# One PSUM bank instead of two for attention products, seven for the rest, and no copy of FFN results

**Profile.** One profiled execution on the slowest core, in us unless ns is written; L12 is line 12 of the kernel. 1 busy time (PEld: TensorE's weight loads), 2 busy tenths in 40 slices (PEclk: granted clock), 3 DMA queues, 4 the chain that ended last, 5 costly groups with the idle time before them and its releaser, 6 DMA issues.

```text
span 923.4 us, 13756 instructions
## 1 busy us (share of the span) xinstructions
PE 892.0 (97%) x4856; PEld 451.7 (49%) x4856; DVE 646.8 (70%) x1488; ACT 466.8 (51%) x923; POOL 231.1 (25%) x379
## 2 busy tenths in 40 slices
PE   5999999999999999999999999999999999999996
PEld 3444444445554654446544474445544465334745
DVE  4469997688867767687798685667887666662431
ACT  2345655564555165555664427564664537656221
POOL 3634332101332132232242122210231122111302
PEclk9999999999999999999999999999999999999998
DMA  8995214011210002672134101340220001000000
GB/s 239 326 277 182 59 52 138 18 35 55 63 35 1 1 25 73 196 232 77 33 101 149 35 13 35 105 136 2 65 86 2 2 1 47 1 2 1 12 11 23
DMA packets 72698, 68.05 MB, mean 74 GB/s; under 512 B 9011, under 2 KB 72115, under 8 KB 72627
## 3 DMA queue, kind: packets, MB, share of 16 engines
q1 hardware_dynamic: 72086, 66.65, 23.4%
q10 hardware_dynamic: 544, 0.52, 0.2%
HBM read 37.40 MB, written 29.36 MB: 72 GB/s over the span
## 4 chain that ended last, share of the span: by engine, by line
PE 89%; DVE 4%; ACT 2%; issue 2%; DMA 1%; SPq 1%; POOL 1%; POOLq 0%; DVEq 0%; ACTq 0%
PE psum_X L1413 24%; PE psum_V L1380 14%; PE psum_X L1330 13%; PE psum_X L1360 12%; PE psum_X L1427 12%; PE psum_X L1393 3%; PE psum_X L1285 3%; DVE row_max L1097 2%; PE psum_X L1336 2%; PE psum_X L1253 2%; ACT probs L1021 1%; DMA wug<-w_up_t 1%; PE psum_X L1301 1%; PE psum_X L1263 1%; PE psum_X L1288 1%
## 5 line engine op out<-in xcount | busy, mean ns | idle before, releaser
L1021 ACT ACTIVATE probs<-psum_X 128x512 f32<-128x512 f32 (+1 forms) x608 | 315.7, 576 | 207.7 <-PE psum_X L1360 197.8
L1413 PE MATMUL psum_X<-late,wug 128*128 128x512 f32 x512 | 249.4, 597 | 2.1 <-ACT late L1035 1.2
L1330 PE MATMUL psum_X<-k_stack,q_stack 96*128 96x512 bf16 (+3 forms) x768 | 208.4, 327 | 2.2 <-ACT probs L1021 1.2
L1360 PE MATMUL psum_X<-q_stack,k_stack 99*128 99x512 bf16 (+3 forms) x768 | 202.5, 326 | 1.6 <-ACT probs L1021 0.8
L1097 DVE TENSOR_REDUCE row_max<-psum_X 128x1 f32<-128x512 f32 (+3 forms) x224 | 137.6, 661 | 31.7 <-PE psum_X L1336 28.0
L927 POOL TENSOR_SCALAR_AFFINE_SELECT probs<-probs 128x512 f32<-128x512 f32 x128 | 83.2, 654 | 278.8 <-ACT probs L1021 278.6
L1100 DVE TENSOR_REDUCE row_max<-psum_X 128x1 f32<-128x512 f32 x192 | 125.4, 681 | 36.9 <-PE psum_X L1330 36.4
L1380 PE MATMUL psum_V<-probs,v_ones 128*32 128x512 f32 (+3 forms) x1536 | 143.8, 492 | 2.4 <-POOL probs L927 1.1
L1103 DVE CUSTOM_DVE_ANT_0 psum_X<-psum_X,mask 128x384 f32<-128x384 f32 (+1 forms) x192 | 116.0, 645 | 31.9 <-PE psum_X L1330 31.0
L1413 PEld LDWEIGHTS psum_X<-late,wug 128*128 128x128 f32 x512 | 92.6, 190 | 71.2 <-issue 54.3
L1427 PE MATMUL psum_X<-wd,hT 128*128 128x256 f32 x512 | 126.2, 380 | 0.9 <-DVE hT L1219 0.9
(11 more groups left out here) (92 smaller groups left out, 668.5 us busy)
## 6 DMA issues: line engine op xcount, KB each, us to landing
k_stack<-k_scratch SPq DMA_DIRECT2D x30, 384.0 KB, 4.4
q_stack<-q_scratch SPq DMA_DIRECT2D x24, 384.0 KB, 4.7
q_scratch<-parts SPq DMA_DIRECT2D x16, 384.0 KB, 3.1
k_scratch<-parts SPq DMA_DIRECT2D x16, 384.0 KB, 3.0
xr<-x SPq DMA_DIRECT2D x8, 512.0 KB, 3.8
q_scratch<-parts SPq DMA_DIRECT2D x16, 256.0 KB, 3.1
k_scratch<-parts SPq DMA_DIRECT2D x16, 256.0 KB, 3.2
out<-xr SPq DMA_DIRECT2D x16, 256.0 KB, 2.1
```

What stands on the lines that cost most here:

```text
L1021: nc.scalar.activation(probs[:, slot, h:h + heads, columns], scores, ACT.Exp, scale=DH ** -0.5)\
L1330: last = nc.tensor.matmul(dst[:, keys * i:keys * (i + 1)], q_stack[0:KS, a, head + i, P * qt - CH * a:P * (qt + 1) - CH * a], k_stack[0:KS ...
L1360: last = nc.tensor.matmul(dst[:, width * i:width * (i + 1)], k_stack[0:KM, head + i, P * kt:P * (kt + 1)], q_stack[0:KM, a, head + i, colu ...
L1413: last = nc.tensor.matmul(psum[bank][:], wug[:, c, j0:j0 + P], x2T[:, c, :], start=(c == 0), stop=(c == DT - 1))
```

**Old kernel.**

- median of 3 runs: 927.23 us (925.04 to 927.34)
- the profiled execution: 925.15 us, span 923.4 us
- TensorE busy (PE): 892.0 us, 97% of the span
- VectorE busy (DVE): 646.8 us, 70%
- ScalarE busy (ACT): 466.8 us, 51%
- GpSimd busy (POOL): 231.1 us, 25%
- granted TensorE clock: 0.997

**Computes.**

```python
def layernorm(x):
    return (x - mean(x)) / sqrt(var(x) + 1e-5)

# attention: 16 heads of 16, keys and values from a latent of 64, causal
x1 = layernorm(x)
q = x1 @ W_DQ.T @ W_UQ.T
c = x1 @ W_DKV.T
k, v = c @ W_UK.T, c @ W_UV.T
attn = softmax(mask(q @ k.T / 4))              # by head, 1024 x 1024
x = x + layernorm((attn @ v) @ W_O.T + b_O)

# FFN: 256 -> 2 x 1024 -> 256, with Hadamard transforms (the kernel folds them into the weights)
h = fwht(layernorm(x) * SU_ug) / 64
h = silu(h @ W_gate.T * (s_gate * 64)) * (h @ W_up.T * (s_up * 64))
h = fwht(h * SU_dp) / 64
x = x + layernorm(h @ W_down.T * (Wscale_dp * 64))
```

**Modification.** Seven banks are X and one is V. The products of a quad now wait for the transposition of the quad just before it, where they waited for the one two before. `dn copy` is gone: the sums and the norm read `dn` in its bank, the norm writes to `ffn_raw` and gives the bank back, and it is the norm that waits for the addition before. The windows that give due times, and two of the scheduler's slacks, have other numbers too, so the order of steps on every engine is laid out anew.

```diff
-BANKS = 6
+BANKS, COLLECTORS = 7, 1
@@ (windows: those of project, scores, context and ffn, and AT_ENDS, change alike)
-    "context": [(0.173, 0.576), (0.677, 1.250)],
-    "ffn": [(0.402, 0.939), (1.052, 1.430)],
+    "context": [(0.038, 0.587), (0.582, 1.155)],
+    "ffn": [(0.397, 0.939), (1.052, 1.412)],
-SLACK = {"PE": 22.0, "ACT": 256.0, "DVE": 33.0, "Pool": 410.0, "SP": 922.0, "FFN": 60000.0}
+SLACK = {"PE": 22.0, "ACT": 256.0, "DVE": 20.0, "Pool": 512.0, "SP": 922.0, "FFN": 60000.0}
@@ follows, pv
-        n = QUADS * a + rest[2] - 2
+        n = QUADS * a + rest[2] - COLLECTORS
@@ follows
-    if kind == "dn copy":
-        other = [("add", b, a, rest[2] - 1)] if rest[2] else [] if first else [("add",) + before + (TC // 2 - 1,)]
-        return [("dn",) + rest + (DN_PARTS - 1,)] + other
     if kind == "dn sums":
-        return [("dn copy",) + rest]
+        return [("dn",) + rest + (DN_PARTS - 1,)]
     if kind == "out norm":
-        return [("lnf root",) + rest]
+        other = [("add", b, a, rest[2] - 1)] if rest[2] else [] if first else [("add",) + before + (TC // 2 - 1,)]
+        return [("lnf root",) + rest] + other
@@ accumulator
-            return f"V{n % 2}", n // 2
+            return f"V{n % COLLECTORS}", n // COLLECTORS
@@ gpsimd, add
-                    pool.wait_ge(ffn_ready, turn[("out norm",) + rest_] + 1)
+                    wait_taken(pool, "dn", b, a, p)
@@ scalar
-                if kind == "dn copy":
+                if kind == "out norm":
                     b, a, p = rest_
                     wait_past(act, out_ready, n)
-                    nc.scalar.activation(ffn_raw[:].rearrange("p t d -> p (t d)"), src[:], ACT.Copy)\
-                      .then_inc(psum_taken[bank], 1)
-                if kind == "out norm":
-                    b, a, p = rest_
                     act.wait_ge(rooted["lnf"], 4 * (turn[("lnf root",) + rest_] + 1))
                     for i in range(2):
                         at = slice(TC * a + 2 * p + i, TC * a + 2 * p + i + 1)
-                        last = nc.scalar.activation(ffn_raw[:, i], ffn_raw[:, i], ACT.Identity,
+                        last = nc.scalar.activation(ffn_raw[:, i], src[:, D * i:D * (i + 1)], ACT.Identity,
                                                     bias=shift["lnf"][:, at], scale=rstd["lnf"][:, at])
-                    last.then_inc(ffn_ready, 1)
+                    last.then_inc(psum_taken[bank], 1)
@@ vector, dn sums
-                    wait_taken(dve, "dn", b, a, p)
+                    wait_filled(dve, "dn", b, a, p)
                     for i in range(2):
-                        last = moments("lnf", TC * a + 2 * p + i, ffn_raw[:, i])
+                        last = moments("lnf", TC * a + 2 * p + i, psum[place("dn", b, a, p)[0]][:, D * i:D * (i + 1)])
```

More of the change, by code:

```diff
@@ L50 @@
 WINDOWS = {
-    "project": [(-0.463, -0.354), (-0.309, -0.260)],
+    "project": [(-0.463, -0.354), (-0.378, -0.329)],
     "values": [(-0.031, 0.257), (0.031, 0.081)],
-    "maxima": [(-0.407, 0.783), (-0.407, 0.783)],
-    "scores": [(0.004, 0.274), (0.400, 1.000)],
-    "context": [(0.173, 0.576), (0.677, 1.250)],
-    "ffn": [(0.402, 0.939), (1.052, 1.430)],
+    "maxima": [(-0.411, 0.779), (-0.411, 0.779)],
+    "scores": [(0.004, 0.274), (0.412, 1.000)],
+    "context": [(0.038, 0.587), (0.582, 1.155)],
+    "ffn": [(0.397, 0.939), (1.052, 1.412)],
 }
-SLACK = {"PE": 22.0, "ACT": 256.0, "DVE": 33.0, "Pool": 410.0, "SP": 922.0, "FFN": 60000.0}
+SLACK = {"PE": 22.0, "ACT": 256.0, "DVE": 20.0, "Pool": 512.0, "SP": 922.0, "FFN": 60000.0}
 TAIL = {"PE": 205.0, "ACT": 140.0, "DVE": 125.0, "Pool": 95.0, "SP": 100.0}
@@ L66 @@
 AT_ENDS = {
[L67 to L71, removed]
+    ("context", 0, 0): (0.154, 0.833), ("ffn", 0, 0): (0.293, 1.180), ("project", 0, 0): (0.006, 0.026),
+    ("scores", 0, 0): (0.419, 0.485), ("values", 0, 0): (0.819, 0.854), ("context", 0, 1): (0.466, 0.941),
+    ("ffn", 0, 1): (1.015, 1.302), ("project", 0, 1): (-0.349, 0.248), ("scores", 0, 1): (0.398, 1.066),
+    ("values", 0, 1): (-0.059, 0.018), ("project", 1, 0): (-0.806, -0.786), ("project", 1, 1): (-0.441, -0.397),
+    ("context", 3, 0): (0.034, 0.181), ("ffn", 3, 0): (0.468, 1.443), ("project", 3, 0): (-0.799, -0.532),
     ("scores", 3, 0): (0.097, 0.304), ("values", 3, 0): (0.097, 0.233), ("context", 3, 1): (0.385, 0.917),
-    ("ffn", 3, 1): (0.817, 1.380), ("project", 3, 1): (-0.419, -0.399), ("scores", 3, 1): (0.348, 0.948),
-    ("values", 3, 1): (0.216, 0.410),
+    ("ffn", 3, 1): (0.814, 1.377), ("project", 3, 1): (-0.412, -0.381), ("scores", 3, 1): (0.362, 0.962),
+    ("values", 3, 1): (0.189, 0.383),
 }
@@ L79 @@
     "wo": "PE", "x2t": "PE", "gu": "PE", "dn": "PE", "wq": "PE", "wug": "PE", "wd": "PE",
-    "xt copy": "ACT", "hi": "ACT", "ckv copy": "ACT", "v copy": "ACT", "exp": "ACT", "x2": "ACT", "x2t copy": "ACT", "tanh": "ACT", "dn copy": "ACT", "out norm": "ACT",
+    "xt copy": "ACT", "hi": "ACT", "ckv copy": "ACT", "v copy": "ACT", "exp": "ACT", "x2": "ACT", "x2t copy": "ACT", "tanh": "ACT", "out norm": "ACT",
     "wq copy": "ACT", "max hi": "ACT", "max cast": "ACT", "wug scale": "ACT", "wd scale": "ACT", "minus": "ACT",
@@ L213, in took @@
         "xt copy": 495, "hi": 495, "ckv copy": 280, "v copy": 495, "x2": 984,
-        "x2t copy": 495, "tanh": 495, "dn copy": 495, "out norm": 984, "wq copy": 495, "wug scale": 590,
+        "x2t copy": 495, "tanh": 495, "out norm": 984, "wq copy": 495, "wug scale": 590,
         "wd scale": 744, "ln1 sums": 1680, "ln1 norm": 1290, "mid": 1060, "join": 176, "max hi": 250, "max rest": 280, "max cast": 250, "max low": 450, "turn": 1250, "back": 660,
@@ L252, in bank_given_back @@
     name = {"xt copy": "xt", "ckv copy": "ckv", "v copy": "v", "row": "sa", "max rest": "mt", "exp": "st",
-            "wo add": "wo", "x2t copy": "x2t", "dn copy": "dn",
+            "wo add": "wo", "x2t copy": "x2t", "out norm": "dn",
             "wq copy": "wq", "wug scale": "wug", "wd scale": "wd"}.get(kind)
@@ L453, in chain_after @@
     if kind == "dn":
-        names = ("dn copy", "dn sums", "lnf root", "out norm", "add", "out")
+        names = ("dn sums", "lnf root", "out norm", "add", "out")
         return [(name,) + rest[:3] for name in names] if rest[3] == DN_PARTS - 1 else []
@@ L461 @@
 IN_ORDER = ("exp", "row", "hi", "mid", "low", "tanh", "gate", "up", "mask", "turn", "back", "wo add", "max hi", "max rest", "max cast", "max low", "max load", "out",
-            "store", "wug scale", "wd fold", "add", "x2", "dn copy")
+            "store", "wug scale", "wd fold", "add", "x2", "out norm")
 class Plan:
@@ L620, in layer @@
         psum = {f"X{i}": ctx.enter_context(nc.psum_tensor(f"psum_X{i}", [P, CH], F32)) for i in range(BANKS)}
-        for i in range(2):
+        for i in range(COLLECTORS):
             psum[f"V{i}"] = ctx.enter_context(nc.psum_tensor(f"psum_V{i}", [P, CH], F32))
@@ L724, in layer @@
         tanh_ready = sem("tanh_ready")
-        ffn_ready = sem("ffn_ready")
         out_ready = sem("out_ready")
```

**Estimate beforehand.** The prediction took TensorE to bound the kernel almost everywhere the change acts. From 927.2 us it took 0.6 for the end and 3.4 for the seventh bank, and added 1.0 for hand-overs: 924.2 us, between 918 and 930.

**Effect.** Run time stayed within half a per cent, down by 0.33%.

The changed kernel takes 922.85 us in the median of 12 runs (921.48 to 925.69), against 925.65 us (925.03 to 927.34) for the kernel before: a ratio of 0.9967, with a 95% interval of 0.9955 to 0.9979. That is 2.8 us, 0.3%, less; the first three of the twelve runs of the kernel before had a median of 927.23. The profiled execution took 923.23 us, with a span of 921.5 us and a granted clock of 0.996.

A forecast was written before the change was run, and what follows sets the result against it.

The forecast's parts named there:

- The change removes no matmul, so most of the span can't move: Whole span: TensorE, busy 892.0 of 923.4 us, bounds the kernel almost everywhere the change acts, and its matmuls stay.
- The seventh bank gains about 3.4 us: TensorE's stages: running further ahead of its readers saves short waits for exponentials and part of its idle time, 3.4 us.
- Inside the span the copies cost nothing: ScalarE, 51% busy: dropping sixteen copies of 597 ns gains nothing except at the end, where one lies on the chain.
- The end moves up by 0.6 us: After the last down projection: the 0.60 us copy leaves the chain and statistics from PSUM cost the same, 0.6 us gained.
- One us for the hand-overs of a single collector: Products of a quad: 31 waits of 1.1 us for the previous transpose, mostly hidden by other work; 1.0 us charged.
- strongest way to a slower kernel: Collector hand-overs: VectorE transposes late, a quarter of 31 exposed, some 8.5 us added, 935 us without bank gain; slower 0.20.

**Why the prediction was right, and which terms of its sum were not.**

The forecast was 924.2 us, within 918 to 930, with faster as the likeliest outcome (0.45); measured were 922.85 us against 925.65. It started from 927.2 us, the median of three runs, so it forecast a gain of 3.0 us, and 2.8 were measured. The direction and the size hold. Two of its terms were far from what they stood for, and that they offset each other is luck.

- **Main cause.** The gain comes from a seventh PSUM bank for the score, projection and FFN stages, in an order of instructions laid out for it. With the changed kernel's order held and this one bank taken away, the kernel took 938.86 us against 922.85: the bank is worth 16.0 us there. Giving the eighth bank back to the products as a second collector took 939.34 us, no better. What the bank shortens is the time in which weight loads for scores wait for ScalarE's exponentials and VectorE's row maxima to give a bank back: 50.8 us without it, 24.0 us with it. The net gain is only 2.8 us since the kernel before had an order fitted to six banks and two collectors.
- **"The change removes no matmul, so most of the span can't move" failed.** TensorE's 97% of busy time was taken as fixed. With one order and the same 4856 matmuls, TensorE was busy for 901.3 us with six banks and for 889.6 with seven. A score matmul took 326 to 327 ns in the mean in both. That the matmuls overlap less when a weight load comes late fits this, but is argued.
- **"The seventh bank gains about 3.4 us" was mis-sized, and looked for in the wrong place.** It was estimated from TensorE's own short waits of 1.2, 0.8 and 0.6 us for exponentials, and from idle time. Those waits did shrink to 0.2 us, but others came, and TensorE's idle time was 31.9 us after and 31.4 before; it is the busy time that fell, from 892.0 to 889.6. The weight loads, which the kernel before shows waiting 25.9 us for the same exponentials, weren't read. The bank was worth nearly five times the estimate in the new order. The sum came out near all the same, as the kernel before had an order that did well with six banks.
- **"Inside the span the copies cost nothing" missed what the copy gives back.** ScalarE, 51% busy, had the time for them. But a copy of 0.6 us freed the bank, and without it an FFN result holds its bank for a median of 5.2 us after its last matmul. With only the copy dropped, in the old order and with six banks and two collectors, the kernel took 928.45 us against 925.48: 3.0 us slower. With the copy put back into the changed kernel and the order laid out anew it took 924.61 us, so no loss from the hold shows with seven banks. By the medians 1.8 of the 2.8 us of gain go with the copy then; the intervals overlap, so how the gain divides isn't shown.
- **"The end moves up by 0.6 us" held.** From the last matmul to the end of the span there were 8.4 us before and 7.8 after, and the statistics took 0.76 us from PSUM against 0.75 from SBUF.
- **"One us for the hand-overs of a single collector" held for the wait, in the new order alone.** The trace shows one such wait of 1.1 us; behind it the clock fell, for some 1.6 us more (below). The forecast priced an open hand-over at 1.1 us: the transpose of 0.72 and an estimated 0.4 for queue and signals, which no row gave. In the traces a transpose starts 0.07 us after the last product (median of 31), and the products that waited start 0.06 us behind it. What opens a hand-over is that VectorE comes late: 3.9 us after the last product at the one wait here, as it was at other work, row maxima mostly. In the order of before, the same structure had five such places, 3.7 to 8.2 us late, with waits of 8.0 us together, and the kernel took 930.61 us. The forecast's strongest way to a slower kernel, transposes served late, is thus real, and it is the new order that avoids it.

Read in steps along the old order: dropping the copy costs 3.0 us, the swap of the bank 2.2 us more (930.61 - 928.45), and the new order gives 7.8 us (930.61 - 922.85). Read from the new order with six banks, the bank gives it all. Neither the structure in the old order nor the new order with the old banks gains. The windows, which give the scheduler its due times, matter too: with those of before the changed kernel took 933.81 us, likely in part because its granted clock was 0.987. What stays open is what six banks and two collectors would take with the new windows, or with others, in an order laid out for them; no run tried it. `Plan` itself computes an end from durations that it assumes: 903.7 us for the kernel before, 900.5 for the changed one, and 910.9 for the kernel before with the new windows and slacks. That speaks against the new numbers alone, but is no measurement.

Perfetto Trace Analysis of the Trainium skill, section "Identifying the Most-Contended Engine", warns that matmul busy time is a poor measure of how near TensorE is to its limit, as matmuls are pipelined. The runs agree: with one order and the same 4856 matmuls, TensorE was 901.3 us busy with six banks and 889.6 with seven, 96% and 97% of the span, while the times were 16.0 us apart. Perfetto Trace Analysis of the Trainium skill also asks, in its section "Matmul Optimizations", to make use of all eight banks. Here both kernels do, so the trace agrees only in part: in the new order the eighth was worth 16.0 us to the stages and nothing to the products.

**What to carry to other kernels.**

Where TensorE reads 97% busy, look at what its weight loads wait for before calling the rest fixed: bank shortage showed there, and little of it in the idle time of the matmuls. The sum of those waits is no price: it fell by 12.2 us where the time fell by 2.8. With six banks for the stages, a copy that freed its PSUM bank early was worth more than its time, so price the removal of one by how much longer the bank is held. A change of buffers in a kernel whose order is laid out beforehand has to be judged with the order laid out again: here the structure in the old order was 5.1 us slower and, with a fitted order, 2.8 us faster. The layout's own end is worth reading first: between the two kernels it differs by 3.2 us, near the 2.8 measured, though for the structure in the old order it gives 7.3 us more where 5.1 were measured.

**What was not expected of the hardware.**

A wait of about a microsecond was followed by a loss larger than itself. TensorE in the changed kernel, in order of time:

```profile
690.16 0.86 PE L1373 MATMUL psum_V<-probs,v_ones 128*32 128x256 f32 x16 [0.63 <-POOL probs L924]
...
693.47 0.39 PE L1353 MATMUL psum_X<-q_stack,k_stack 99*128 99x512 bf16 x1 [0.45 <-DVE row_max L1096]
...
695.72 2.66 PE L1373 MATMUL psum_V<-probs,v_ones 128*32 128x512 f32 x16 [1.12 <-DVE late L1150]
698.31 1.77 PE L1393 MATMUL psum_X<-ident,late 128*128 128x128 f32 x8
```

Its clock (third column from the right) in that stretch:

```profile
690.00:700.00 10.00, 8.27 (x58) 3.78 (x59) 8.27 (x29) 6.24 (x13) 4.25 (x9) 0.83 0.02 4
```

The wait of 1.12 us is for this transpose of VectorE's, which comes 3.9 us after the last product of its quad (690.16 + 0.86):

```profile
694.96 0.71 DVE L1150 STREAM_TRANSPOSE late<-psum_V 128x512 f32<-128x512 f32 x1
```

The same place in the kernel before, where the granted clock is 1.00 throughout these 10 us:

```profile
695.71 1.71 PE L1380 MATMUL psum_V<-probs,v_ones 128*32 128x512 f32 x16 [0.46 <-POOL probs L927]
697.35 1.09 PE L1400 MATMUL psum_X<-ident,late 128*128 128x128 f32 x8
```

After idle pieces of 0.63, 0.45 and 1.12 us within some six, the granted clock fell to its lower level, 1.2 GHz, for a part of the stretch: it averages 0.58 and 0.56 from 696 to 698 and from 698 to 700 us, and 1.00 before and behind. That these idle pieces brought it about is read from this one place, and no run tested it. The sixteen products and eight transposes took 2.66 + 1.77 us where they had taken 1.71 + 1.09: some 1.6 us more, beside the wait of 1.1 us. The scatter of the changed kernel's runs goes with the clock as well: 921.5 to 921.8 us at 0.997 and 0.998, 925.2 to 925.7 us at 0.994 and 0.995.
